# Last-tap products of a depthwise convolution moved from GpSimd to ScalarE, taps spread over nine pairs

**Profile.** The page is one execution under the profiler, slowest core; times in us unless marked ns, Lnnn a source line. Parts: engine busy times, 40 slices in busy tenths (PEclk is TensorE's granted clock), DMA queues, the critical chain, the costliest instruction groups (busy, mean ns, idle before and its releaser), DMA issues.

```text
span 4312.9 us, 79662 instructions
## 1 busy us (share of the span) xinstructions
PE 3989.5 (93%) x22752; PEld 2062.2 (48%) x22752; DVE 4014.0 (93%) x5162; ACT 3472.8 (81%) x6549; POOL 1667.3 (39%) x1316
## 2 busy tenths in 40 slices
PE   5999999999999999999999999999999999999884
PEld 2444545444554444545454454444545444554442
DVE  2599999999999999999999999999999999999996
ACT  3878888888888888888888888888888888888772
POOL 0143343343343343343343344343343343344335
PEclk9999999999999999999999999999999999999996
DMA  1133342333333333342333333333342333332233
GB/s 48 28 66 63 60 80 47 69 73 63 68 66 61 62 73 63 60 81 46 68 75 63 68 66 61 62 74 63 59 81 46 67 74 64 67 67 46 57 63 62
DMA packets 100122, 272.37 MB, mean 63 GB/s; under 512 B 14946, under 2 KB 23394, under 8 KB 93476
## 3 DMA queue, kind: packets, MB, share of 16 engines
q0 software_dynamic: 65536, 184.58, 24.6%
q1 hardware_dynamic: 34116, 82.27, 7.4%
HBM read 77.68 MB, written 25.69 MB: 24 GB/s over the span
## 4 chain that ended last, share of the span: by engine, by line
PE 48%; DVE 25%; issue 19%; ACT 5%; DVEq 1%; DMA 1%; SPq 0%; POOL 0%; ACTq 0%; POOLq 0%
DVE acc L1028 17%; PE pg L654 12%; PE pmisc L568 6%; PE pmisc L582 6%; PE pg L657 5%; PE pvu L641 5%; DVE hid L1006 4%; PE pmisc L540 2%; PE pmisc L525 2%; PE pmisc L542 2%; ACT MV L813 2%; PE pvu L627 2%; PE pmisc L518 1%; PE pmisc L584 1%; PE pmisc L548 1%
## 5 line engine op out<-in xcount | busy, mean ns | idle before, releaser
L1028 DVE SCALAR_TENSOR_TENSOR acc<-hpad,w,acc 128x1024 f32<-128x1024 f32 (+1 forms) x2304 | 2828.1, 1253 | 130.2 <-ACT acc L843 127.7
L654 PE MATMUL pg<-MV,VU 128*128 128x512 f32 x2048 | 1164.1, 651 | 33.2 <-ACT VU L821 25.8
L830 ACT ACTIVATE g<-pg 128x512 f32<-128x512 f32 x1536 | 910.4, 593 | 113.4 <-PE pg L657 59.2
L1006 DVE TENSOR_REDUCE hid<-g 128x192 f32<-128x1536 f32 x512 | 892.0, 1742 | 0.0
L423 POOL TENSOR_SCALAR tapped<-hpad,w 128x1024 f32<-128x1024 f32 x256 | 875.7, 3421 | 21.8 <-ACT hpad L761 12.4
L433 POOL DMA_DIRECT2D acc<-tapped x256 | 237.4, 928 | 1527.7 <-DVE acc L1028 1445.6
L813 ACT ACTIVATE MV<-pvu,cst 64x512 f32<-64x512 f32 x1024 | 694.3, 678 | 17.0 <-PE pvu L627 7.4
L568 PE MATMUL pmisc<-x,w 96*128 96x512 f32 (+1 forms) x1024 | 545.4, 636 | 7.4 <-ACT hpad L772 6.4
L582 PE MATMUL pmisc<-acc,w 128*96 128x256 f32 x2048 | 499.9, 387 | 46.8 <-ACT acc L852 32.3
L657 PE MATMUL pg<-MV,VU 128*64 128x512 f32 x2048 | 527.6, 592 | 0.0
L641 PE MATMUL pvu<-wVU,y 97*64 97x192 f32 x4096 | 446.7, 339 | 20.3 <-ACT MV L813 17.6
(11 more groups left out here) (101 smaller groups left out, 4410.8 us busy)
## 6 DMA issues: line engine op xcount, KB each, us to landing
acc<-tapped POOLq DMA_DIRECT2D x256, 512.0 KB, 4.9
xin<-in_x_dram SPq DMA_DIRECT2D x32, 768.0 KB, 5.7
invb<-rows_dram SPq DMA_DIRECT2D x32, 768.0 KB
x<-in_x_dram POOLq DMA_DIRECT2D x128, 192.0 KB, 3.9
res<-x POOLq DMA_DIRECT2D x128, 192.0 KB, 4.3
out_dram<-res SPq DMA_DIRECT2D x128, 192.0 KB, 2.3
hpad<-hpad SPq DMA_DIRECT2D x112, 33.0 KB, 3.5
g<-in_consts_dram SPq DMA_DIRECT2D x1, 640.0 KB
```

The costliest lines, as they stand in the source:

```text
L654: last = nc.tensor.matmul(ps[:, :], VU[:, r, part, 0:ONE128], cols[part], start=True, stop=True)
L830: nc.scalar.activation(g[:, p % 2, part, :, :], pg[(3 * p + part) % 2][:, :].rearrange("p (n k) -> p n k", k=KN), ACT.Gelu).then_inc(gelu_ ...
L1006: nc.vector.tensor_reduce(hid[:, c % 2, j, :, :], g[:, r], op=ALU.max, axis=AX.X).then_inc(hid_ready, 1)
L1028: nc.vector.scalar_tensor_tensor(out=dst, in0=src, scalar=wk, in1=dst, op0=ALU.mult, op1=ALU.add).then_inc(tap_done, 1)
```

**Old kernel.**

| what | value |
|---|---|
| median of three runs | 4314.84 us |
| profiled execution, its own time | 4314.56 us |
| span of the profile | 4312.9 us |
| TensorE matmul busy | 3989.5 us (93%) |
| VectorE busy | 4014.0 us (93%) |
| ScalarE busy | 3472.8 us (81%) |
| GpSimd busy | 1667.3 us (39%) |
| granted TensorE clock, mean | 0.974 |
| 2400 to 2800 us: TensorE, VectorE, ScalarE, GpSimd busy | 380.2, 389.7, 337.6, 157.0 us |
| 2010.3 to 2018.1 us: the same | 7.80, 7.80, 7.71, 0.00 us of 7.80 |
| 2057.5 to 2066 us: the same | 8.35, 7.42, 7.46, 4.96 us of 8.50 |
| GpSimd product of tap 8 (L423), 256 | 3421 ns mean |
| ScalarE tap 0 (L843) | 1140 ns median |

**Task.**

```python
# layer 0, windows of 64 nodes, C = 96, O = 192
idx = knn_idx(nodes, 9)
feat = concatenate([x_i, x_j - x_i], axis=-1)
h = gelu(einsum('bnkc,oc->bnko', feat, ew) * es + et, approximate=False)
h = max(h, axis=2)
x = affine(conv1x1(h, fc2_w, fc2_b), fc2_s, fc2_t) + x
# layer 1, 96 -> 576 -> 96 channels
h = relu(bn(einsum('oc,bchw->bohw', w1, x)))
h = conv3x3_depthwise(h, wd, padding=1)          # nine taps per channel
h = relu(bn(h))
x = x + bn(einsum('oc,bchw->bohw', w2, h))
```

**Modification.** Three things. The product of tap 8 of the four full groups is an ACTIVATE (Copy, scaled) on ScalarE in place of a tensor_scalar on GpSimd, into four `tapped` buffers in place of two; groups 0 and 1 have theirs one pair earlier than before. The 36 taps of VectorE per strip go over nine pairs in place of eight, and the DMA additions of groups 2 and 3 over two pairs. In every fourth pair the last or the fifth tap comes ahead of the join of a chunk's maxima. GpSimd's copy of the strip's last rows now waits for the product of the strip before. To make room `acc` holds the half group in half the columns.

```diff
-TAP_COUNTS = [5, 4, 4, 5, 5, 5, 4, 4]
-PRODUCT_AT = {1: 0, 2: 1, 6: 2, 7: 3}
-SUM_AT = {5: (0,), 6: (1,), 9: (2, 3)}
+TAP_COUNTS = [3, 4, 4, 4, 5, 5, 5, 4, 2]
+PRODUCT_AT = {0: 0, 1: 1, 6: 2, 7: 3}
+SUM_AT = {5: (0,), 6: (1,), 9: (2,), 10: (3,)}
...
-          for n in range(SLOTS)}
+          for n in range(len(TAP_COUNTS))}
...
+def sums_of(g, start, n):
+
+    return slice(g * STRIP * W + start, g * STRIP * W + start + n)
...
-        acc = sb("acc", [128, 2, 5, STRIP * W])
-        tapped = sb("tapped", [128, 2, STRIP * W])
+        acc = sb("acc", [128, 2, (2 * FULL + 1) * STRIP * W // 2])
+        tapped = sb("tapped", [128, FULL, STRIP * W])
...
                 if due(count := last_tap(s - 1, gr)):
                     pool.wait_ge(tap_done, count)
                 pool.sem_inc(pool_passed, 1)
+                if due(count := FULL * (s - 1) + gr + 1):
+                    pool.wait_ge(product_done, count)
+                pool.sem_inc(pool_passed, 1)
...
-            def tap_product(b, p, o, t, s, gr):
-
-                fb, fp = when(b, p, o - w1_slot(*w1_last(t, gr)))
-                pool.wait_ge(misc_evac, job_at(fb, fp, "w1", w1_last(t, gr)))
-                pool.sem_inc(pool_passed, 1)
-                if due(count := 16 * (s if gr < 2 else s + 1)):
-                    pool.wait_ge(tap_sum[(gr + 2) % FULL], count)
-                pool.sem_inc(pool_passed, 1)
-                nc.gpsimd.tensor_scalar(tapped[:, gr % 2, :].rearrange("p (row col) -> p row col", col=W),
-                                        hpad[:, gr, 2:2 + STRIP, 2:2 + W], wd[:, gr, TAPS - 1:TAPS], None,
-                                        ALU.mult).then_inc(product_done, 1)
...
-                nc.gpsimd.dma_start(acc[:, t % 2, gr, :], tapped[:, gr % 2, :],
+                nc.gpsimd.dma_start(acc[:, t % 2, sums_of(gr, 0, STRIP * W)], tapped[:, gr, :],
                                     accum_op=ALU.add).then_inc(tap_sum[gr], 16)
...
+            def tap_product(b, p, s, gr):
+
+                if due(count := 16 * s):
+                    act.wait_ge(tap_sum[gr], count)
+                nc.scalar.activation(tapped[:, gr, :].rearrange("p (row col) -> p row col", col=W),
+                                     hpad[:, gr, 2:2 + STRIP, 2:2 + W], ACT.Copy,
+                                     scale=wd[:, gr, TAPS - 1:TAPS]).then_inc(product_done, 1)
...
                     for o, t, s, groups in due_in(TAP0_LATE, b, p):
                         for gr in groups:
                             tap0(b, p, o, t, s, gr)
+                    for _, t, s, gr in due_in(PRODUCT_AT, b, p):
+                        tap_product(b, p, s, gr)
                     for _, t, s, groups in due_in(RELU2_AT, b, p):
                         for gr in groups:
                             relu2(s, t % 2, gr)
...
+                    last = min(len(taps) - 1, 4) if p % PPC == 0 else 4
...
-                    for a in taps[3:4]:
+                    for a in taps[3:last]:
                         tap(*a)
                     if new:
                         feature_a(P + 3, p + 3)
                     if valid(P - 1, NPAIRS):
                         maxima(P - 1, p - 1)
+                    for a in taps[last:]:
+                        tap(*a)
                     if p % PPC == 0:
                         bc, c = (b, p // PPC - 1) if p else (b - 1, CHUNKS - 1)
                         if valid(bc, B):
                             join_self(b, p, bc, c)
-                    for a in taps[4:]:
-                        tap(*a)
```

More of the change, by code:

```diff
@@ L490, in image @@
                         add_x1(b, p, o, t, s, q)
-                    for o, t, s, gr in due_in(PRODUCT_AT, b, p):
-                        tap_product(b, p, o, t, s, gr)
                     if p % 16 in XN_AT and valid(bi, B):
@@ L581, in shared_job @@
                     for gr in range(FULL):
-                        nc.tensor.matmul(ps[0:C, 0:4 * W], w2T[:, gr, :], acc[:, par, gr, q * 4 * W:(q + 1) * 4 * W],
+                        nc.tensor.matmul(ps[0:C, 0:4 * W], w2T[:, gr, :], acc[:, par, sums_of(gr, q * 4 * W, 4 * W)],
                                          start=(gr == 0), stop=False)
                     last = nc.tensor.matmul(ps[0:C, 0:4 * W], w2T[:, FULL + q // 2, :],
-                                            acc[:, par, FULL, (q % 2) * 4 * W:(q % 2 + 1) * 4 * W],
+                                            acc[:, par, sums_of(FULL, (q % 2) * 4 * W, 4 * W)],
                                             start=False, stop=True)
@@ L842, in tap0 @@
                 rows = STRIP if gr < FULL else STRIP // 2
-                nc.scalar.activation(acc[:, t % 2, gr, 0:rows * W].rearrange("p (row col) -> p row col", col=W),
+                nc.scalar.activation(acc[:, t % 2, sums_of(gr, 0, rows * W)].rearrange("p (row col) -> p row col", col=W),
                                      hpad[:, gr, 0:rows, 0:W], ACT.Copy, scale=wd[:, gr, 0:1]).then_inc(tap0_done, 1)
+            def tap_product(b, p, s, gr):
[4 more added lines that the diff above has]
+                                     scale=wd[:, gr, TAPS - 1:TAPS]).then_inc(product_done, 1)
             def relu2(s, par, gr):
@@ L851, in relu2 @@
                 n = STRIP * W if gr < FULL else STRIP * W // 2
-                nc.scalar.activation(acc[:, par, gr, 0:n], acc[:, par, gr, 0:n], ACT.Relu,
+                nc.scalar.activation(acc[:, par, sums_of(gr, 0, n)], acc[:, par, sums_of(gr, 0, n)], ACT.Relu,
                                      bias=shd[:, gr:gr + 1], scale=scd[:, gr:gr + 1]).then_inc(relu_done, 1)
@@ L1021, in tap @@
                 src = hpad[:, gr, dy:dy + n, dx:dx + W]
-                dst = acc[:, sp_, gr, 0:n * W].rearrange("p (row col) -> p row col", col=W)
+                dst = acc[:, sp_, sums_of(gr, 0, n * W)].rearrange("p (row col) -> p row col", col=W)
                 wk = wd[:, gr, k:k + 1]
```

**Estimate beforehand.** TensorE (95 to 96% busy) and VectorE (about 96%) were taken to bound the loop together. From 4315 us, less 98 for VectorE's relief, plus 35 for new TensorE waits, came 4252 us, range 4190 to 4325.

**Effect.** Faster: a run takes 4.8% less time than it did.

The changed kernel takes 4105.9 us (median of four runs, 4102.94 to 4109.52) against 4314.3 us: a ratio of 0.9517, 95% interval 0.950 to 0.953, so 208 us or 4.8% less. The range of the prediction ended at 4190.

What follows compares the result with a forecast made beforehand.

Steps and rivals of the forecast that it cites:

- The direction: Whole kernel: the change makes it faster, chance 0.8; same 0.07, slower 0.13.
- the stretched taps: VectorE taps beside GpSimd's 256 products: 248 us of stretch, 200 us of VectorE time given back by removing the products.
- VectorE's relief: TensorE's waits ending on VectorE's chain, 300 to 4100 us: at most 123 us can be saved, 80% taken, 98 us.
- A levelled order and a tap in front of the join: VectorE's pairs: ninth pair levels the load, a tap covers most of the join's 0.23 us wait, 27.6 us in all.
- ScalarE's 292 us of new work: 256 products at ends of pairs 0, 1, 6, 7: ScalarE from 3473 to about 3765 us, 35 us of new TensorE waits.
- The strongest case against: ScalarE hands over the gathers' evacuations about 0.6 us late in four loaded pairs, 150 us: 4365 us; slower had chance 0.13.

**Why the prediction was wrong.**

The direction was right, and so was the first link, the stretched taps. The way from there to the kernel's time was wrong: 63 us were forecast, 208 came, because TensorE's waits on VectorE were taken as the most that could be saved, and VectorE's own waits were left out.

The main cause: before the change VectorE, in its own order of work, set the pace of the loop, with its taps stretched beside GpSimd's products and with waits of its own before taps and join. The change took off both. With the products alone moved to ScalarE the kernel took 4156.6 us (-159), with the new order of taps and join alone 4220.7 us (-95), with both 4105.9 us (-208). VectorE is 192.5 us less busy, waits 126 us less before taps and join, and waits 102 us more for TensorE's scores. That VectorE set the pace before is shown by the waits: from 300 to 3900 us it waited 103 us for ScalarE's tap 0, the scaled copy that starts a group's sum, and never for TensorE, which waited 110.5 us on VectorE's chain. With the new order and GpSimd's products it was busy 99.6% of the loop. After the change it waits 100 us for TensorE, and TensorE never on its chain. The two parts together give less than their 254 us in sum. That TensorE, 98.2% busy from 400 to 3800 us, is the bound now is argued, not tested by a faster TensorE; but it fits that leaving out ScalarE's 292 us of products saved only about 13 us, and that taps longer by 110 us beside a spare GpSimd load cost only 18.

Step by step:

- *GpSimd's products stretch the taps by about 248 us, of which VectorE gets 200 back.* Right within 10%. The mean full tap fell from 1348 to 1278 ns and the half tap from 919 to 748, 140 + 88 = 228 us; VectorE's busy time fell by 192.5 us. The mean of one tap is no usual tap, though: 160 of 2304 taps held 208 us of it, and the median tap stayed at 1271 ns. The Trainium skill, "SBUF — State Buffer", section "Who interferes with whom", says that a VectorE instruction with two SBUF inputs contends with a GpSimd instruction that reads SBUF, and not with one that only writes it. The runs here agree: in the changed kernel, two spare GpSimd products of 480 elements at each of the four old places per strip, their results unused, made full taps 1311 ns and half taps 846 ns, four at each place made them 1353 and 903, while four fills that read nothing left full taps at 1285 ns.

- *VectorE's relief can save at most TensorE's 123 us of waits on VectorE's chain, and 80% of it.* This is the step that failed. These waits went entirely (110.5 us of them from 300 to 3900 us), and over the whole span TensorE's idle time fell by 123 us (323.4 to 200.1); that this is the same number is chance, since it holds the start and the end and other waits that grew. But they were no ceiling: even all 123 us, at no cost elsewhere, would have left 4192 us. TensorE's busy time fell as well, by 88.5 us for the same 22752 matmuls. Its busy time was taken as a fixed amount of work, and it is not. What set the gain was VectorE's own time, 192.5 us of work and 126 us of waits before taps and join, less the 102 us that it now waits for TensorE.

- *Why TensorE's busy time fell.* In the kernel before, a feature that VectorE handed over late, behind a half tap of 2.85 us, left TensorE at 4.85 of 7 us busy, and in the next 6.9 us it had a mean granted clock of 0.51, about its level of 1.2 GHz instead of 2.4: 17 matmuls where the next 6.7 us had 44. The mean clock over the span was 0.974 before and 0.987 after. Taken as time at half clock, that is 2 x 0.026 x 4313 = 224 us before and 2 x 0.013 x 4101 = 107 us after. Half the difference, at most 58 us, is then work that TensorE no longer does slowly. The other 30 us of the 88.5 no run here explains. They are hardly the clock's: with four spare GpSimd products per place the mean clock was 0.973, as low as before, and TensorE's busy time was still 31 us less (3958.9). Nor is GpSimd's product ahead of every loss of clock: the kernel after still has 6 in the loop. The Trainium skill, "TensorE: Matmul & The Clock Gate", section "What's actually happening", has a gate that lowers the array's clock by how busy TensorE has just been; these rows agree.

- *A levelled order and a tap in front of the join save up to 27.6 us, and no more was counted.* Much too little, and a term that the prediction left out without a reason. The wait before the join did go (30.2 to 0.7 us), but the larger part was VectorE's wait before taps for ScalarE's tap 0: 130.2 us before, 21.2 us with the new order alone. The prediction did not count it, although its own tap rows give it: 127.7 us of idle time that ended on tap 0. With the products alone moved and the old order kept it even grew to 187.0 us, as VectorE came earlier to taps that were not ready.

- *ScalarE's 292 us of new work costs 35 us of TensorE's time.* The products took 292.2 us by their own rows, but ScalarE's busy time, in which overlapping records count once, grew only from 3472.8 to 3694.2 us and not to 3765. The price was about 13 us, measured by leaving the products out (4092.7 us), and TensorE's waits on the VU copy grew only from 25.4 to 29.4 us. The strongest case against, ScalarE late in every loaded pair at 150 us, did not come.

Left open is what the full stretch costs in the new order with all else equal, and how the 95 us of the order divide between the nine pairs, the tap ahead of the join, the spread additions and the four buffers, which were not run apart; the buffers were also in the run with the products alone. A spare GpSimd load that stretched the taps by 110 us cost 18 us, because VectorE's slack took it; one that stretched them by 215 us brought the kernel to 4318.3 us, but there GpSimd's own lateness held up TensorE too (47.0 us of waits for the norms).

**What to carry to other kernels.**

When two engines are both about 95% busy, the waits of one on the other are not the most that can be saved. Look at both: which of them never waits for the other in the loop, and what it waits for besides. That engine's own waits (here 130 us for tap 0) belong into the sum too. An account of busy and idle time closes for every engine, so it sizes the parts but does not tell the bound; runs with one part of the change at a time do. Reads of SBUF by GpSimd beside VectorE work with two SBUF inputs cost VectorE here 228 us for 256 products, 0.9 us each, and moving them paid even though it left ScalarE 90% busy. A wait of TensorE can cost more than its length, by the lower clock behind it.

**What the runs showed of the hardware.**

A GpSimd product of 480 elements per partition took 1478 ns at the least and 2033 ns in the mean of the run with four at each place, a fill of the same size 498 ns in the median and 611 ns in the mean, both beside a busy VectorE:

```profile
L435 POOL TENSOR_SCALAR spare<-w x1024: 1478/1987/4172, 174.5 to 4272.6; 128x480 f32<-128x480 f32 x171
```

```profile
L435 POOL MEMSET spare<- x1024: 492/498/2158, 174.9 to 4069.9; 128x480 f32 x171
```

The columns are the least, median and longest duration in ns. I had expected a length nearer to that of the fill. ScalarE did the whole product of 1024 elements in 1141 ns, where GpSimd took 3421.
